# Maximum and row sum of three causal attention units: VectorE passes replaced by eight ScalarE exponentials

### What does this kernel compute?

```python
scores = jnp.einsum('bhqd,bhkd->bhqk', q, k) / np.float32(np.sqrt(HD))
causal = jnp.tril(jnp.ones((S, S), dtype=bool))
scores = jnp.where(causal[None, None], scores, NEG)
attn = jax.nn.softmax(scores, axis=-1)
o = jnp.einsum('bhqk,bhkd->bhqd', attn, v).transpose(0, 2, 1, 3).reshape(B, S, H * HD)
```

### What was edited?

For units 0 to 2 (`SUMMED = 3`) VectorE scales the negated maxima into a small tile `ntop`, and ScalarE reads the scores straight from PSUM with eight exponentials of 128x64, one for each batch, whose bias is a column of `ntop` and which also write the row sums to `den`. VectorE's subtraction and its sum drop out for these units; its reciprocal stays. PE's scores of units 1 to 3 wait for the exponentials (`a_exp`) in place of the subtraction (`a_sub`). Units 3 to 7 are computed as before.

```diff
+        ntop = sb("ntop", [P, 2, 8])
...
             def unit_exp(n):
 
-                exp_half(U0 + n - n % 2, n % 2, float(P) ** -0.5)
+                c = n % 2
+                if n < SUMMED:
+
+                    sc.wait_ge(s["a_top"], n + 1)
+                    if n >= 2:
+                        sc.wait_ge(s["a_attT"], U0 + n - 1)
+                    for b in range(8):
+                        g = slice(S * b, S * b + S)
+                        ins = nc.scalar.activation(prob[:, c, g], ps[:, 4, g], ACT.Exp, scale=float(P) ** -0.5,
+                                                   bias=ntop[:, c, b:b + 1], accum_out=den[:, 8 * c + b:8 * c + b + 1])
+                    ins.then_inc(s["a_exp"], 1)
+                else:
+                    sc.wait_ge(s["a_sub"], U0 + n + 1 - SUMMED)
+                    nc.scalar.activation(prob[:, c, :], prob[:, c, :], ACT.Exp,
+                                         scale=float(P) ** -0.5).then_inc(s["a_exp"], 1)
...
                 if n == 0:
                     pe.wait_ge(s["kv_raw"], 6)
+                elif n <= SUMMED:
+                    pe.wait_ge(s["a_exp"], U0 + n)
                 else:
-                    pe.wait_ge(s["a_sub"], U0 + n)
+                    pe.wait_ge(s["a_sub"], U0 + n - SUMMED)
...
                 V.tensor_reduce(mx[:, 8 * (n % 2):8 * (n % 2) + 8], scores_b, AX, ALU.max).then_inc(s["a_max"], 1)
+                if n < SUMMED:
+                    dve.wait_ge(s["a_max"], U0 + n + 1)
+                    V.tensor_scalar(ntop[:, n % 2, :], mx[:, 8 * (n % 2):8 * (n % 2) + 8], -float(P) ** -0.5, None,
+                                    ALU.mult).then_inc(s["a_top"], 1)
...
             def unit_sum(n):
 
-                softmax_sum(U0 + n - n % 2, n % 2, 8, S)
+                d = den[:, 8 * (n % 2):8 * (n % 2) + 8]
+                dve.wait_ge(s["a_exp"], U0 + n + 1)
+                if n >= SUMMED:
+                    V.tensor_reduce(d, prob[:, n % 2, :].rearrange("p (b k) -> p b k", k=S), AX,
+                                    ALU.add).then_inc(s["a_sum"], 1)
+                    dve.wait_ge(s["a_sum"], U0 + n + 1 - SUMMED)
+                V.reciprocal(rden[:, 8 * (n % 2):8 * (n % 2) + 8], d).then_inc(s["a_den"], 1)
...
             unit_top(0)
             rotate(2, 0)
-            unit_minus(0)
             raw_range(0)
             rotate(2, 1)
             unit_top(1)
             rotate(3, 0)
-            unit_minus(1)
             unit_sum(0)
             raw_range(1)
             raw_range(2)
             rotate(3, 1)
             unit_top(2)
             row_scales(8, 32, 18, 3)
-            unit_minus(2)
             unit_sum(1)
             row_bounds(8, 32)
...
+SUMMED = 3
```

More of the change, by code:

```diff
@@ L174, in build @@
             "x_new",
-            "a_w_h", "a_w_l", "a_proj", "a_act", "a_dve", "a_scores", "a_max", "a_sub", "a_exp", "a_sum", "a_den",
+            "a_w_h", "a_w_l", "a_proj", "a_act", "a_dve", "a_scores", "a_max", "a_top", "a_sub", "a_exp", "a_sum", "a_den",
             "a_norm", "a_attT", "a_attT_act", "a_attT_dve", "a_out", "a_out_act", "a_out_dve",
@@ L1329, in _ @@
             unit_output(6)
-            pe.wait_ge(s["a_sub"], U0 + 8)
+            pe.wait_ge(s["a_sub"], U0 + 8 - SUMMED)
             turn_norm(4, (0,))
```

### Where does the old version spend its time?

The page is one execution under the profiler, slowest core; times in us unless marked ns, Lnnn a source line. Parts: engine busy times, 40 slices in busy tenths (PEclk is TensorE's granted clock), DMA queues, the critical chain, the costliest instruction groups (busy, mean ns, idle before and its releaser), DMA issues.

```text
span 449.4 us, 8730 instructions
## 1 busy us (share of the span) xinstructions
PE 382.5 (85%) x3418; PEld 326.3 (73%) x3418; DVE 334.8 (75%) x762; ACT 203.2 (45%) x351; POOL 195.7 (44%) x200
## 2 busy tenths in 40 slices
PE   1888888798968999872888588999899999999996
PEld 1666666678946888752767477998788878878985
DVE  6378898988974675679798989974477888836535
ACT  3245565757642433340340255635634554654431
POOL 2014243344514877633263567882407534750220
PEclk9998999998998999987696779999899999999999
DMA  8500211101225332100000000004000000000001
GB/s 299 221 26 13 77 62 32 42 4 42 92 102 193 122 114 86 43 0 0 1 1 0 0 1 2 1 1 165 1 1 2 0 1 1 0 2 1 0 1 47
DMA packets 6518, 20.22 MB, mean 45 GB/s; under 512 B 968, under 2 KB 1224, under 8 KB 6224
## 3 DMA queue, kind: packets, MB, share of 16 engines
q1 hardware_dynamic: 6480, 19.70, 12.3%
HBM read 19.13 MB, written 0.56 MB: 44 GB/s over the span
## 4 chain that ended last, share of the span: by engine, by line
PE 52%; DVE 29%; POOL 8%; issue 7%; ACT 3%; DMA 1%; DVEq 0%; POOLq 0%; ACTq 0%
PE ps L1394 10%; PE ps L195 6%; PE ps L196 5%; PE ps L189 5%; PE ps L1102 4%; PE ps L191 4%; PE ps L190 4%; PE ps L1016 3%; PE ps L1217 3%; PE ps L1258 2%; DVE qB L1603 2%; POOL stg L335 2%; DVE prob L1516 2%; DVE den L1522 1%; DVE mx L1514 1%
## 5 line engine op out<-in xcount | busy, mean ns | idle before, releaser
L1394 PEld LDWEIGHTS ps<-q1s,hid 128*128 128x128 f32 (+1 forms) x512 | 64.7, 192 | 9.1 <-issue 4.5
L1394 PE MATMUL ps<-q1s,hid 128*128 128x128 f32 (+1 forms) x512 | 67.3, 279 | 1.3 <-DVE hid L2016 1.3
L2029 DVE SCALAR_TENSOR_TENSOR hid<-ps,msc,act 128x512 f32<-128x512 f32 x56 | 41.8, 748 | 29.7 <-PE ps L1394 23.4
L848 ACT ACTIVATE act<-ps,msc 128x512 f32<-128x512 f32 x56 | 38.4, 687 | 54.1 <-PE ps L196 52.1
L195 PE MATMUL ps<-xh,w13T 128*128 128x512 f32 x112 | 49.6, 443 | 4.4 <-DVE xl L1480 1.6
L196 PE MATMUL ps<-xl,w13T 128*128 128x512 f32 x112 | 44.6, 398 | 0.0
L329 POOL TENSOR_TENSOR prob<-prob,rden 128x512 f32<-128x512 f32 x24 | 24.7, 1044 | 40.9 <-DVE rden L1524 40.9
L497 POOL TENSOR_TENSOR room<-room,hid 128x512 f32<-128x512 f32 x14 | 17.9, 1279 | 54.5 <-DVE hid L2016 54.4
L386 POOL TENSOR_TENSOR hid<-hid,room 128x512 f32<-128x512 f32 x22 | 29.8, 1357 | 21.2 <-ACT room L700 10.2
L540 ACT ACTIVATE prob<-prob 128x512 f32<-128x512 f32 x26 | 16.3, 626 | 38.3 <-DVE prob L1914 21.8
L1699 DVE TENSOR_TENSOR hid<-act,ps 128x512 f32<-128x512 f32 x22 | 15.1, 686 | 21.0 <-ACT act L688 16.1
(11 more groups left out here) (267 smaller groups left out, 1065.2 us busy)
## 6 DMA issues: line engine op xcount, KB each, us to landing
room<-gates_dram SPq DMA_DIRECT2D x10, 512.0 KB, 5.5
stg<-wm_dram SPq DMA_DIRECT2D x8, 448.0 KB, 4.7
wst<-w_dram SPq DMA_DIRECT2D x8, 257.0 KB, 4.2
st<-wm_dram SPq DMA_DIRECT2D x4, 448.0 KB, 4.7
st<-wl_dram SPq DMA_DIRECT2D x1, 1280.0 KB, 9.2
room<-gu_dram SPq DMA_DIRECT2D x1, 1152.0 KB, 6.5
cT<-ctx_dram SPq DMA_DIRECT2D x2, 512.0 KB, 6.7
room<-d_dram SPq DMA_DIRECT2D x1, 704.0 KB, 7.6
```

What stands on the lines that cost most here:

```text
L848: nc.scalar.activation(act[:, c, :], bank(c), ACT.Silu, scale=msc[:, g:g + 1]).then_inc(s["m_act"], 1)
L1394: ins = T.matmul(ps[:, 6 + c, P * t:P * t + P], hid[r, c, P * t:P * t + P], w2T[r, m, :], start=(m == lo and t == 0), stop=(m == hi), skip ...
L2029: V.scalar_tensor_tensor(hid[:, c, :], bank(2 + c), msc[:, g:g + 1], act[:, c, :], ALU.mult, ALU.mult).then_inc(s["m_up"], 1)
```

### How fast was the old version?

| | before |
|---|---|
| median of 3 runs | 453.68 us (453.43 to 453.85) |
| profiled execution: its own time, span of its profile | 451.2 us, 449.4 us |
| mean granted PE clock | 0.945 of full speed |
| PE busy | 382.5 us (85%) |
| DVE (VectorE) busy | 334.8 us (75%) |
| ACT (ScalarE) busy | 203.2 us (45%) |
| POOL (GpSimd) busy | 195.7 us (44%) |
| ACT exponentials, L540, 128x512 (all attentions) | 26, median 630 ns each |

### What happened to the run time?

Slower: a run takes 0.62% more time than it did.

| | before | after |
|---|---|---|
| median of 19 runs | 453.68 us (450.08 to 457.50) | 456.52 us (453.64 to 459.28) |
| profiled execution: its own time, span of its profile | 451.2 us, 449.4 us | 455.12 us, 453.3 us |
| mean granted PE clock | 0.945 | 0.940 |
| DVE busy | 334.8 us | 332.1 us |
| ACT busy | 203.2 us | 208.8 us |

The ratio after to before is 1.0062, with a 95% interval of 1.0040 to 1.0085: slower, by 2.84 us between the medians. The busy times moved as the change says: VectorE, which still takes the maxima but no longer subtracts and sums for three units, has 2.7 us less to do, ScalarE 5.6 us more. The loss is in the order of waits. Line 1230 is now the first instruction of a unit's scores on PE (1213 before), 1924 the maximum (1907), 767 the eight exponentials, 1927 the small scaled copy.

What follows compares the result with a forecast made beforehand. The prediction took the chain of waits through the single scores bank as the bound: PE's next scores 1.5 us late after unit 0, 4.6 after unit 1, 3.7 after unit 2, of which 3.5 us at the end; 457.1 us, between 454.0 and 461.0.

Steps and rivals of the forecast that it cites:

- the chain runs through the scores bank: First units, 236 to 256 us: PE's scores of a unit start only when the bank of the unit before is free.
- Price of eight exponentials: ScalarE's reading of the scores bank in each changed unit: 0.40 us per exponential, 3.2 us in all (2 to 4.5).
- Price of the scaled copy: VectorE's copy between maximum and exponentials: 0.2 us; in unit 0 maximum ends at 237.0, copy at 237.2.
- Second unit: Exponentials behind ScalarE's key copy, 249.7 to 252.9; third scores 4.6 us later, VectorE's third maximum waiting until about 255.7.
- most of this reaches the end: Behind the third unit PE is nearly unbroken, so of 3.7 us at its restart 3.5 us reach the end.
- The other side: Eight exponentials under 2 us: bank released as early as now, VectorE's freed 3.5 us count, about 452.8 us; faster 0.10.

### Why was the prediction right?

The main cause is that the single bank of scores stays occupied longer. Before, 2.06 us passed in the first unit and 2.25 us in the third from the end of VectorE's maximum to PE's next scores, with other work of VectorE and then its subtraction of 128x512 (0.68 us) between. With the change 3.51 and 3.49 us passed: a scaled copy of 0.8 us and eight exponentials of 128x64, each with a read of its accumulator, of 2.49 us. PE's scores of the fourth unit began 2.56 us later, the output of the attention 2.55 us later, and the kernel took 2.84 us more. The larger part is the eight exponentials: with one of 128x512 for each unit in their place (the maxima and row sums of seven of eight batches left out) the bank was read in 0.79 us, both releases came 1.7 us sooner than with the change, the fourth scores began 1.66 us sooner than before and the kernel took 451.98 us against 453.95. The smaller part is the copy, which GpSimd's add held: with the add put behind it the copy took 0.17 us, the two releases came 0.66 and 0.62 us sooner than with the change, and the fourth scores began 0.92 us later than before.

Luck has a share in the number and in the direction. With the add put behind the copy, copy and exponentials have the lengths that the prediction would have had with a right price of the exponentials, 0.17 and 2.48 us, and that kernel could not be told from the one before (ratio 1.0006, interval 0.9971 to 1.0042; medians 455.57 and 453.77 us). It is the unforeseen hold of the copy that made the kernel slower clear of the noise; the prediction came to its figure without it, by a price of the exponentials that was 0.7 us too high.

Point by point:

- That the chain runs through the scores bank, and that its release moves from VectorE to ScalarE, held. In the trace after, copy and exponentials stand on the chain of waits in place of the subtraction, for the first and the third unit.
- Price of eight exponentials: predicted 0.40 us each and 3.2 in all, measured a pitch of 0.29 and 2.49 in all; 0.7 us too much. With the accumulator outputs taken away eight took 1.75 us, so the read of an accumulator, which the prediction could not price from its rows, is about 0.09 us of each pitch.
- Price of the scaled copy: predicted 0.2 us, measured 0.81; 0.6 us too little. It is held until GpSimd's add of the rotated queries ends. In the first unit the two errors cancel: the next scores were forecast 1.5 us late and came 1.46 us late.
- Second unit: the third scores were forecast 4.6 us late and came 3.5 us late, and the step that followed failed. The prediction let VectorE's third maximum wait for them, until 2.3 us later than before. With the change they ended at 254.27 us of the trace, and the maximum started at 254.66 behind VectorE's own quantisation ranges and rotations of queries, 1.3 us later than before. (With the copy at 0.17 us VectorE did wait for them, 0.78 us.) With the change in the second unit alone, that unit cost about 0.2 us.
- The second maximum came 1.80 us late: 1.46 from the first unit and 0.34 in which PE did the same matmuls at a granted clock of 0.50 in place of 0.54, which can be chance, since with the second unit alone changed, the same program up to there, it was 0.67 and the stretch 0.94 us shorter than before. From the second maximum to the third VectorE gained 0.48 us: one subtraction and one sum less, about 0.6 us each, one copy of 0.7 us more. The third unit then cost 1.24 us (4.17 us from maximum to the next scores, 2.93 before). The sum is 1.80 - 0.48 + 1.24 = 2.56 us at the fourth scores, where 3.7 had been forecast, and of that 3.5 for the end (3.5 us on 453.68 make 457.2, put down as 457.1); the mis-sized term is the second unit's wait.
- That most of this reaches the end held: 2.56 us at the fourth scores, 2.55 us at the output.
- The other side was named as "if eight exponentials take under 2 us, then the bank is released as early as now". The direction was right: with one exponential the kernel was faster than before. The condition was not: with eight in 1.75 us (row sums given back to VectorE) the first release still came 0.73 us later than before, and 0.6 us of that is the hold of the copy, which the prediction did not have. The time of 452.8 us named for this side does not follow from the 3.5 us that it counts as freed, which would make 450.2.

The hold of the copy agrees with the Trainium skill, GPSIMD Engine Reference, section "Key points", which says that GpSimd shares its SBUF interfaces with VectorE and that they contend when the VectorE instruction runs in a two-port mode or has two SBUF inputs. Here a scalar_tensor_tensor with two SBUF inputs was held for about 0.6 us, whereas the rotations, which read PSUM and one SBUF input beside the same add, kept their 0.74 us. The tensor_scalar, with one SBUF input, was held just as long; whether it ran in a two-port mode no trace shows. That section gives no size for it; the size is from these traces.

### What carries over to other kernels?

Where one buffer links two engines, price the path from the moment it is full to the moment it is free, instruction by instruction, and not the busy time that is moved: ScalarE had been idle for 5.7 us here and still became the slower reader. Eight exponentials of 128x64 with row sums took 2.49 us where one of 128x512 took 0.79. Before a tiny VectorE instruction goes on such a path, look at what GpSimd runs at that moment.

### What did the runs show of the hardware that had not been expected?

A VectorE instruction of eight elements a row between SBUF tiles, which takes 0.17 us alone, took 0.79 to 0.82 us when GpSimd was in an elementwise add of two SBUF tiles, and ended with it; this was so for two forms of the copy, and for a tensor_tensor of 24 elements a row in the kernel before (0.92 us), and the wait went when the add was moved. VectorE's maxima of a 128x1024 SBUF tile beside such an add were not held: 1.21 us, as without it. An activation's accumulator output is an instruction of its own in the trace (0.19 to 0.25 us each) and raised the pitch of 128x64 exponentials from about 0.21 to 0.29 us.
